# Regrouped silus, four-deep decay and transposed-state rings, and B's diagonal blocks by an AND in a selective-scan kernel

**Trace summary.** How to read it: one execution, slowest core, us unless ns; L and a number is a source line. 1 busy time by engine, 2 the same in 40 slices (tenths; PEclk the granted TensorE clock), 3 DMA queues, 4 the chain that set the end, 5 groups by cost and what they waited for, 6 DMA issues and landing times.

```text
span 3147.7 us, 61412 instructions; the slowest of 8 cores (3114.0 to 3147.7 us)
## 1 busy us (share of the span) xinstructions
PE 2272.5 (72%) x19847; PEld 1506.1 (48%) x20096; DVE 2451.6 (78%) x1337; ACT 2251.1 (72%) x2626; POOL 1825.7 (58%) x1416
## 2 busy tenths in 40 slices
PE   2667667777577777777657877777766888777768
PEld 2344444544354555555435544555534555455534
DVE  2777777788577888888758887888866888888866
ACT  4677677667477788778757787778846888788832
POOL 0743544444766555666695665665587666556552
PEclk9887887878789888998878998898887888989889
DMA  6578877765778778878858878787776788877774
GB/s 134 97 125 156 136 134 136 132 117 104 162 153 155 145 150 171 175 164 170 180 102 173 172 162 163 167 155 155 152 168 139 167 160 159 156 148 160 156 191 127
DMA packets 1113110, 474.21 MB, mean 151 GB/s; under 512 B 1049248, under 2 KB 1049504, under 8 KB 1112608
## 3 DMA queue, kind: packets, MB, share of 16 engines
q1 hardware_dynamic: 1090304, 394.17, 64.8%
q0 software_dynamic: 22496, 76.10, 10.0%
HBM read 207.74 MB, written 57.44 MB: 84 GB/s over the span
## 4 chain that ended last, share of the span: by engine, by line
ACT 27%; PE 23%; issue 17%; DVE 15%; DMA 11%; POOL 4%; SPq 2%; ACTq 1%; DVEq 0%; POOLq 0%
DVE hb L925 14%; PE pM_t L545 8%; DMA hT_c<-hb 4%; ACT dA_b L798 4%; ACT dA_a L798 4%; ACT dA_c L798 3%; ACT L798 3%; PE pY_t L530 3%; PE pX_b L510 3%; DMA hT_a<-hb 3%; ACT L761 2%; PE pY_t L538 2%; ACT L752 2%; ACT ut L761 2%; DMA xnT<-h_xnT 1%
## 5 line engine op out<-in xcount | busy, mean ns | idle before, releaser
L1035 POOL TENSOR_TENSOR hb<-hb,Cbc 128x1024 bf16<-128x1024 bf16 x256 | 544.5, 2128 | 177.8 <-DVE carry L932 122.0
L925 DVE TENSOR_TENSOR_SCAN hb<-dA_a,carry,pX_b 128x1024 bf16<-128x1024 f32 x128 | 298.7, 2333 | 105.5 <-ACT dA_a L798 60.6
L925 DVE TENSOR_TENSOR_SCAN hb<-dA_c,carry,pX_b 128x1024 bf16<-128x1024 f32 x128 | 298.6, 2333 | 95.9 <-ACT dA_c L798 57.6
L925 DVE TENSOR_TENSOR_SCAN hb<-dA_b,carry,pX_b 128x1024 bf16<-128x1024 f32 x128 | 298.6, 2333 | 87.2 <-ACT dA_b L798 51.8
L545 PE MATMUL pM_t<-xnT,wx 128*128 128x512 bf16 x961 | 309.7, 465 | 52.4 <-DMA xnT<-h_xnT 23.6
L925 DVE TENSOR_TENSOR_SCAN hb<-dA_a,carry,pX_a 128x1024 bf16<-128x1024 f32 x128 | 299.0, 2336 | 41.5 <-PE pX_a L510 15.6
L925 DVE TENSOR_TENSOR_SCAN hb<-dA_c,carry,pX_a 128x1024 bf16<-128x1024 f32 x128 | 298.9, 2335 | 40.0 <-DMA hT_c<-hb 15.2
L925 DVE TENSOR_TENSOR_SCAN hb<-dA_b,carry,pX_a 128x1024 bf16<-128x1024 f32 x128 | 299.1, 2336 | 30.0 <-PE pX_a L510 13.7
L510 PE MATMUL pX_b<-BD,dtuT_a 128*128 128x128 bf16 x2048 | 174.7, 234 | 170.6 <-DVE hb L925 170.6
L510 PE MATMUL pX_b<-BD,dtuT_b 128*128 128x128 bf16 x2048 | 175.1, 235 | 146.6 <-DVE hb L925 146.6
L545 PE MATMUL pM_t<-xnT,wz 128*128 128x512 bf16 x960 | 266.3, 412 | 11.8 <-ACT ff L813 7.3
(11 more groups left out here) (204 smaller groups left out, 6016.2 us busy)
## 6 DMA issues: line engine op xcount, KB each, us to landing
ygt<-h_yg SPq DMA_DIRECT2D x28, 512.0 KB, 4.8
xres<-x POOLq DMA_DIRECT2D x28, 512.0 KB, 7.7
wo_a<-h_WoU SPq DMA_DIRECT2D x25, 512.0 KB, 4.5
wo_b<-h_WoU SPq DMA_DIRECT2D x25, 512.0 KB, 5.5
wo_c<-h_WoU SPq DMA_DIRECT2D x25, 512.0 KB, 4.6
wo_d<-h_WoU SPq DMA_DIRECT2D x25, 512.0 KB, 4.5
wo_e<-h_WoU SPq DMA_DIRECT2D x25, 512.0 KB, 4.6
wo_f<-h_WoU SPq DMA_DIRECT2D x25, 512.0 KB, 4.3
```

Of the source, the lines that this page charges most:

```text
L925: vector.tensor_tensor_scan(out=hb[:, hb_of(g), :], data0=dA[g % 3][:], data1=pXt[g % 2][:], initial=first, op0=ALU.mult, op1=ALU.add).the ...
L1035: gpsimd.tensor_tensor(out=h, in0=h, in1=Cbc[:, k, :], op=ALU.mult).then_inc(gH, 1)
```

**Starting point.**

- median of 3 runs: 3147.52 us (3142.96 to 3199.62)
- span of the profiled execution: 3147.7 us; all cores 3114.0 to 3147.7
- PE busy: 2272.5 us, 72%
- VectorE busy: 2451.6 us, 78%
- ScalarE busy: 2251.1 us, 72%
- GpSimd busy: 1825.7 us, 58%
- DMA queue of the hardware kind: 64.8% of 16 engines' span
- granted TensorE clock, core 0: 0.869 of full speed

**Task.**

```
xn = layernorm(x)
x_s, z, B, C, dt = split(xn @ W_in.T)
x_s = silu(conv4(x_s) + conv_b)                 # along time, depthwise
dt  = softplus(dt @ W_dt.T + b_dt)
h_t = exp(dt_t * A) * h_(t-1) + dt_t * B_t * x_s_t   # 16 states a channel
y   = sum_n(h * C) + x_s * D
y   = y * silu(z)
attn = layernorm(xn + y @ W_out.T) * ln_g + ln_b
out = x + attn + (xn @ CB.T) * SCB / 127 + bias
```

**Change tried.**

- ScalarE's ring of decay tiles (dA) and the ring of transposed states (hT) have four buffers instead of three, and PE takes the transposed states one scan later; ut has two buffers. The scratch for dynamic DMA is set to 4096 bytes.
- The silu of z, the copy of Y out of PSUM and the silu of the convolution stand together in slot 5 (they were in slots 4 and 6); the convolution moves to slot 3 of PE. The four passes of softplus stand in slots 7, 8, 9 and 10 instead of two each in 8 and 9. The output's evacuations move from slots 0 and 1 to 1 and 2.
- BD is built on VectorE, one block after each scan of a window's last step, by a bitwise AND of a diagonal mask with pairs of B values as 32-bit integers; it was a multiply on GpSimd (VectorE for the first window). CD stays on GpSimd in other places of its list.
- PE's output products are spread over slots 11 to 15, the products with the kept states are in slots 7, 11, 15 and 2, and the load of the next window's xnT comes two slots earlier and in two halves.

```diff
-NH = 3
-LAG = 3
+NH = 4
+NE = 4
+LAG = 4
...
-    nc = bass.Bass("TRN2", target_bir_lowering=False)
+    nc = bass.Bass("TRN2", target_bir_lowering=False, dynamic_dma_scratch_size=4096)
...
+        Ct = [sb("Ct_a", [128, NTB, NT], BF16), sb("Ct_b", [128, NTB, NT], BF16)]
+        Bt = [sb("Bt_a", [128, NTB, NS, 2], BF16), sb("Bt_b", [128, NTB, NS, 2], BF16)]
+        diagm = sb("diagm", [128, 128], mybir.dt.int16)
...
-        ut = sb("ut", [128, T], BF16)
+        ut = [sb("ut_a", [128, T], BF16), sb("ut_b", [128, T], BF16)]
...
-        dA = [sb("dA_" + c, [128, T], F32) for c in "abc"]
+        dA = [sb("dA_" + c, [128, T], F32) for c in "abcd"]
         hb = sb("hb", [128, 5, T], BF16)
-        hT = [sb("hT_" + c, [128, NTB, 128], BF16) for c in "abc"]
...
-                    if n == 10 and p < NSTEP:
+                    if n == 10 and j == NJ - 2 and s >= 0 and w + 1 < NW:
+
+                        sync.wait_ge(pZ, 2 * s + 4)
+                        sync.wait_ge(qXS[1], 16 * NTB * (w + 1))
+                        for h in range(2):
+                            hs = slice(h * 512, (h + 1) * 512)
+                            ws = slice((w + 1) * T + h * 512, (w + 1) * T + (h + 1) * 512)
+                            sync.dma_start(out=xnT[:, :, hs], in_=h_xnT[:, :, ws]).then_inc(qXW[h], 16)
+                    if n == 11 and p < NSTEP:
...
-                    if n == 12 and j == NJ - 2 and s >= 0 and w + 1 < NW:
-
-                        sync.wait_ge(pZ, 2 * s + 4)
-                        sync.wait_ge(qXS[1], 16 * NTB * (w + 1))
-                        sync.dma_start(out=xnT[:], in_=h_xnT[:, :, (w + 1) * T:(w + 2) * T]).then_inc(qXW, 16)
...
-                    if w == 0:
-                        tensor.wait_ge(vBD, n + 1)
-                    else:
-                        tensor.wait_ge(gBD, (w - 1) * NS + n + 1)
+                    tensor.wait_ge(vBD, w * NS + n + 1)
...
+                        if kind1 == "x" and p1 >= NJ:
+                            tensor.wait_ge(qXW[1], 16 * (p1 // NJ))
                         project(kind1, p1, 1, range(0, 4))
                     if n == 2 and kind1 is not None:
                         project(kind1, p1, 1, range(4, 8))
 
-                    if more and n == 4:
+                    if more and n == 3:
...
-                    if more and n == 6:
+                    if more and n == 5:
...
+                    if i is not None and n == 12:
+                        evacuated(kind2, p2, 1)
+                        ln_small(i)
...
-                    if q is not None and n == 12:
...
-                    if q is not None and n in (11, 12, 13, 14):
-                        m0, m1 = {11: (0, 4), 12: (4, 10), 13: (10, 17), 14: (17, 24)}[n] if i is not None else {
-                            11: (0, 6), 12: (6, 12), 13: (12, 18), 14: (18, 24)}[n]
+                    if q is not None and n >= 11:
+                        m0, m1 = 5 * (n - 11), min(5 * (n - 10), 24)
                         half_tile(q, m0, m1)
                     if 0 <= 16 * s + n - LAG and not kept((n - LAG) % NS):
                         do_y(16 * s + n - LAG)
-                    if s >= 0 and n in (8, 13):
-                        do_y_kept(4 * s + (n - 8) // 5)
-                    if s >= 1 and n in (1, 2):
-                        do_y_kept(4 * s - 3 + n)
+                    if s >= 0 and n in (7, 11, 15):
+                        do_y_kept(4 * s + (n - 7) // 4)
+                    if s >= 1 and n == 2:
+                        do_y_kept(4 * s - 1)
...
-                scalar.copy(out=CB[wb][:, i % NTB, :], in_=ps[:, 128:156]).then_inc(aSM, 1)
+                scalar.copy(out=Ct[wb][:, i % NTB, :], in_=ps[:, 128:140])
+                scalar.copy(out=Bt[wb][:, i % NTB, :, :], in_=ps[:, 140:156].unsqueeze(2).to_broadcast([128, NS, 2])).then_inc(aSM, 1)
...
-                    if p >= 1:
-                        scalar.wait_ge(pY, NT * (p - 1) + 1)
-                        scalar.wait_ge(gDTU, p)
-                    scalar.activation(out=ut[:, hs], in_=pM[:, hs], func=AF.Silu,
+                    if p >= 2:
+                        scalar.wait_ge(pY, NT * (p - 2) + 1)
+                        scalar.wait_ge(gDTU, p - 1)
+                    scalar.activation(out=ut[p % 2][:, hs], in_=pM[:, hs], func=AF.Silu,
...
-                        if g >= 3:
-                            scalar.wait_ge(vS, g - 2)
-                        scalar.activation(out=dA[g % 3][:], in_=dt[s % 2][:], func=AF.Exp,
+                        if g >= NE:
+                            scalar.wait_ge(vS, g - NE + 1)
+                        scalar.activation(out=dA[g % NE][:], in_=dt[s % 2][:], func=AF.Exp,
                                           scale=A_neg[:, j * NS + n:j * NS + n + 1]).then_inc(aE, 1)
-                    if n in (0, 1) and qp is not None:
-
...
-                    if n == 4 and s >= 1:
...
+                    if n == 5 and kind1 == "x":
+                        take_x(p1, 0)
+                        take_x(p1, 1)
+                    if n == 5 and kind1 == "z":
+                        take_z(p1)
+                    if n == 5 and s >= 1:
                         scalar.wait_ge(pY, NT * s)
                         scalar.wait_ge(pYK, 4 * s)
...
-                    if n == 4 and kind1 == "x":
-                        take_x(p1, 0)
-                        take_x(p1, 1)
-                    if n == 4 and kind1 == "z":
-                        take_z(p1)
-                    if n == 6 and more:
+                    if n == 5 and more:
                         take_u(p)
-                    if n == 8 and more:
+                    if n == 7 and more:
...
+                    if n == 8 and more:
...
+                    if n == 10 and more:
...
-                    if n == 10 and t2 is not None:
+                    if n in (11, 12) and kind2 == "x":
+                        take_x(p2, n - 11)
...
-                    if n == 14 and ts is not None:
+                    if n == 13 and ts is not None:
                         ln_small(ts)
-                    if n == 13 and t2 is not None:
+                    if n == 14 and t2 is not None:
...
+            def build_BD(w, n):
+
+                mask = diagm[:].bitcast(mybir.dt.int32)
+                vector.tensor_tensor(out=BD[:, n, :, :].bitcast(mybir.dt.int32), in0=mask.unsqueeze(1).to_broadcast([128, NTB, 64]),
+                                     in1=Bt[w % 2][:, :, n, :].bitcast(mybir.dt.int32).to_broadcast([128, NTB, 64]),
+                                     op=ALU.bitwise_and).then_inc(vBD, 1)
...
+            vector.wait_ge(vM, 1)
             for n in range(NS):
-                vector.tensor_tensor(out=BD[:, n, :, :], in0=identb[:].unsqueeze(1).to_broadcast([128, NTB, 128]),
-                                     in1=CB[0][:, :, NT + n].unsqueeze(2).to_broadcast([128, NTB, 128]), op=ALU.mult).then_inc(vBD, 1)
+                build_BD(0, n)
...
-                if not kept(n) and tc >= NH:
-                    vector.wait_ge(qH[tc % NH], 16 * (tc // NH))
+                if not kept(n) and tc >= 3:
+                    vector.wait_ge(qH[(tc - 3) % NH], 16 * ((tc - 3) // NH + 1))
...
+                s, n = divmod(g, NS)
+                w, j = divmod(s, NJ)
+                if j == NJ - 1 and w + 1 < NW:
+                    if n == 0:
+                        vector.wait_ge(aSM, NTB * (w + 2))
+                    vector.wait_ge(pX, g + 1)
+                    build_BD(w + 1, n)
...
-            def build_BD(w, n):
-
-                gpsimd.wait_ge(pX, 16 * (NJ * w - 1) + n + 1)
-                gpsimd.tensor_tensor(out=BD[:, n, :, :], in0=identb[:].unsqueeze(1).to_broadcast([128, NTB, 128]),
-                                     in1=CB[w % 2][:, :, NT + n].unsqueeze(2).to_broadcast([128, NTB, 128]),
-                                     op=ALU.mult).then_inc(gBD, 1)
...
                 if s == 0:
-                    for n in range(NS):
-                        if not kept(n):
-                            build_CD(0, n)
+                    build(0, 0, NT)
...
-                if turn:
-                    build(w + 1, 0, 3)
...
+                if turn:
+                    build(w + 1, 0, 2)
                 if j == 0 and 1 <= s < NSTEP:
-                    build(w, 14, 20)
+                    build(w, 8, 9)
+                if 0 <= s < NSTEP:
+                    times_C(4 * s + 1)
...
-                    build(w + 1, 10, 14)
-                if 0 <= s < NSTEP:
-                    times_C(4 * s + 2)
+                    build(w + 1, 5, 8)
```

More of the change, by code:

```diff
@@ L75, in build_nc @@
             "aC", "aE", "aXS", "aU", "aDT", "aZ", "aYS", "aOA", "aOB", "aST", "aRS", "aSM", "aS2", "aR2", "aSQ", "aV", "aFR")]
[L76 to L81, removed]
+        vC, vS, vK, vTI, vXN, vBD, vR, vT2, vO, vM = [sem(n) for n in (
+            "vC", "vS", "vK", "vTI", "vXN", "vBD", "vR", "vT2", "vO", "vM")]
```

(114 more changed lines are left out.)

1 line of the change is left out of this document (removed).

**Effect.** Run time went down by 9.9%.

The changed kernel takes 2838.61 us (median, 2835.5 to 2877.12) against 3146.86 us: a ratio of 0.9011, 95% interval 0.898 to 0.9042, 308 us saved. The prediction was 2988 us with a range of 2910 to 3075; the direction held, the size did not: 159 us were forecast. Medians are of all executions of a kernel, while a ratio leaves out those in which the cores of one die ran at a lower clock and took some per cent longer.

The account below looks back on a forecast made before the run. VectorE's scans and their waits bound the kernel. Gains of 150 us (decay tiles), about 20 (turns) and perhaps 30 (transposed states, xnT), taken as 200, less 40 for new waits, leave 160: 2988 us, between 2910 and 3075.

Parts of the forecast that it names:

- What bounds the kernel: VectorE's 1024 scans of about 2.33 us, 2380 us; nearly all the rest is what they wait for.
- The waits for ScalarE's decay tiles: Scans' waits for ScalarE, 265 us, about 4 us a step; 150 us counted as won.
- softplus' spreading: On ScalarE, no slot takes much over a scan; part of the 150 us, no size of its own.
- The table loads: On ScalarE, two of four loads leave most steps: some 120 of 1.283 us, or 154 us.
- New waits on PE: 40 us taken off for new waits, PE and DMA queues being about three quarters busy.
- The turns: Three B and C rebuilds: 90 us extra idle, 50 us back, 33 us of ANDs, net about 20 us.
- The transposes: Transposed-state buffers and the earlier reload of xnT give perhaps 30 us more.
- The way to no gain that was named: Late convolution: grouped gaps outlast four buffers by 3 us, new transpose waits; near 3130 us; within 2% given 0.12.

**Why the prediction was wrong in size.**

**What bounds the kernel: right.** The prediction named VectorE's scans and what they wait for. The 308 us are VectorE's idle time, down by 337 us, less 29.5 us more of busy time.

**The waits for ScalarE's decay tiles: the mis-sized term, and the step that failed.** The prediction took 150 of 265 us as won, reasoning from fewer table loads and one more scan of lead (lead: how far ScalarE's finished tiles are ahead of the scans). The scans' waits for ScalarE fell by 247 us, to 17.6. What it overlooked stood in ScalarE's own row of the profile before: 232 us of idle time in front of Y's copy out of PSUM, in slot 4, waiting for PE's last product of the step before. That wait comes just ahead of the burst of silus and table loads, and ScalarE works in order, so whatever lead it had was spent there. **This is the main cause of the measured outcome:** the copy was moved behind z's silu, and ScalarE now enters the burst with the ring full. With the copy alone put back ahead of z's silu, the changed kernel took 3023.75 us instead of 2838.61, 185 us more. In the kernel before, a fourth decay buffer alone gave nothing (ratio 0.9997, interval 0.9974 to 1.002) while the wait in front of the copy grew from 232.4 to 399.4 us; the same buffer with z's silu and the copy in slot 5 gave 123 us. The later copy without the buffer was not tried in the kernel before. The 185 us are not all the old loss: up to 85 us of them is PE's convolution at half clock, which the kernel before did not have (405 ns a product there, 604 ns with the copy put back). The 123 us are the nearer measure of what the copy and the buffer are worth together from the old kernel.

**Which parts matter, and which don't.** Each was undone alone in the changed kernel: the copy's place 185 us, the fourth decay buffer 99 us, PE's convolution and dt projection one slot earlier 79 us, the two silus in one group 39 us; softplus spread over four slots 0 us, B's blocks on VectorE some tens of us of open size, and for the output products a cost was not shown. The first four alone come to 402 us, more than the 308 us saved: they are links of one chain and must not be summed. The prediction credited softplus' spreading with a share, and that was wrong. The fourth transposed-state buffer with PE's later taking of these states, the second ut buffer and the places of the products with the kept states were not undone singly.

**The table loads: right in number, small in worth.** Some 120 loads of 1.283 us went. Brought back by parting the two silus, they cost 39 us of the kernel, a quarter of their 154 us on ScalarE. The Trainium skill, ScalarE: Activation LUTs, What ACT_TABLE_LOAD costs, states about 1283 ns for each load; the trace agrees, with a mean of 1283 ns.

**New waits on PE: wrong in sign.** The prediction took 40 us off for new waits of the scans for PE and for transposes. The scans' waits for PE's X fell from 175.3 to 79.8 us. Of the 95.5 us, 60 fell in the six steps at the turns of the window (85.6 to 25.4 us), where PE had stood for B's blocks from GpSimd: with the blocks built on GpSimd again these waits were back at 92.7 us. The rest fell in the other steps; there no run singles out a cause. What can bring such waits back is lateness of ScalarE: with Y's copy put back ahead of z's silu, PE stood 225 us before its convolution, and the scans' waits for X rose to 284.9 us, with the amount of PE's work unchanged.

**The turns: right that they gain, too small.** The prediction put 20 us net on them (50 of 90 us, less 33 us for the new work of VectorE). Measured, the turns (the last step of a window and the first of the next) gave 60.5 us net; by the profiled run with B's blocks back on GpSimd, about 21 us of these are due to that move. It gained 67 us of waits for X and cost VectorE 68 us of ANDs, twice the 33 us forecast (1.4 us each and not 0.7), but it also spared the scans 14 us of waits for ScalarE at the turns. What made the rest was not tried by itself; C's blocks, the multiplies by C and xnT's load had all changed places there. PE's 23.6 us of waiting for xnT are gone.

**The transposes: wrong.** The prediction hoped for up to 30 us from the fourth transposed-state buffer and xnT's earlier load together. Waits of the scans for transposes rose from 89.5 to 102.7 us. By the code the buffer can't relieve that wait: a scan still waits for the transpose of three states before, since hb, which holds the scans' results, has three slots for such states, as before. This was read, not tried.

**The way to no gain that was named** had the convolution late, so that ScalarE's pause between two decay tiles, in which it does the silus and table loads, outlasts the four buffers. The danger was real, as the run with the convolution one slot later shows (79 us lost). In the changed kernel as it is, the convolution's silu waits 33.3 us for the convolution over the whole run.

**What to carry to other kernels.**

Before making a ring deeper, look at the producer's own waits: lead is spent at the first wait that the ring does not govern, and that is read in the producer's rows, not in the consumer's. Put such a wait behind work that is ready and as late as its consumers allow. In a list worked in order, an instruction of 1 us in the wrong place cost 185 us here, up to 85 of them by a slower clock on PE, while 120 table loads of 1.3 us in a place with lead cost 39 us.

**What the hardware showed that was not expected.**

**A wait for GpSimd inside a VectorE instruction.** The AND takes 0.68 us when GpSimd leaves it alone: in the run with B's blocks on GpSimd, the 16 ANDs of the first window took 682 to 693 ns, against 1219 ns for the multiply that made the same blocks before. In the changed kernel, where those at the turns stand among scans and GpSimd's multiplies, the mean of the 32 for windows 2 and 4 was 1290 ns, half of them still taking 0.71 us or less (durations as min/median/max ns; the row for windows 1 and 3 holds the first window's 16 too):

```profile
L919 DVE TENSOR_TENSOR BD<-diagm,Bt_a x32: 659/681/5420, 71.5 to 1433.2; 128x512 int32<-128x512 int32 x32
L919 DVE TENSOR_TENSOR BD<-diagm,Bt_b x32: 658/711/2617, 708.7 to 2109.2; 128x512 int32<-128x512 int32 x32
```

The long ones, in order of time at a turn of the changed kernel, and GpSimd beside them:

```profile
1406.68 2.23 DVE L919 TENSOR_TENSOR BD<-diagm,Bt_a 128x512 int32<-128x512 int32 x1
1408.83 2.33 DVE L941 TENSOR_TENSOR_SCAN hb<-dA_b,carry,pX_b 128x1024 bf16<-128x1024 f32 x1
1411.09 2.62 DVE L919 TENSOR_TENSOR BD<-diagm,Bt_a 128x512 int32<-128x512 int32 x1
...
1406.45 1.91 POOL L1031 TENSOR_TENSOR CD<-identb,Ct_a 128x1024 bf16<-128x1024 bf16 x1
...
1411.04 2.12 POOL L1148 TENSOR_TENSOR dtu<-dt_a,ut_a 128x1024 bf16<-128x1024 bf16 x1
```

Both ANDs began just after a GpSimd instruction and ended 0.55 us after its end (1406.45 + 1.91 = 1408.36 and 1406.68 + 2.23 = 1408.91; 1413.16 and 1413.71), as if they could start only then. The scan between them ran beside GpSimd in its usual 2.33 us. The Trainium skill, SBUF — State Buffer, in SBUF: two separate sides, states that VectorE's operations with two SBUF inputs and GpSimd's share a pair of ports that one of them holds for a whole instruction; by that rule the AND waits and the scan, one of whose tensors lies in PSUM, does not, and the trace agrees on both.

**PE's clock pays for the wait a second time.** With Y's copy put back ahead of z's silu in the changed kernel, PE stood before its convolution in 60 of the steps, 217 us in all, and the convolution then ran slowly. Two stretches of that run (busy us of PE, PE loads, VectorE, ScalarE, GpSimd, then granted clock, DMA share, GB/s):

```profile
1210.60:1214.50 3.90, 3.75 (x10) 2.68 (x11) 0.54 (x1) 1.18 (x3) 3.06 (x4) 0.50 1.07 231
...
1257.50:1262.00 4.50, 4.12 (x52) 2.91 (x49) 3.45 (x2) 4.39 (x5) 2.69 (x2) 1.00 0.17 49
```

The first holds a convolution before which PE had stood 3.87 us: the granted clock was 0.50, the level of 1.2 GHz, and its eight products took 3.75 us. The second lies behind another convolution and has 1.00, 2.4 GHz. In the changed kernel, where PE did not stand, the eight products took 2.11 us at a granted clock of 1.00. Over the run a product of the convolution took 604 ns on average against 410, and all of them 221.6 us against 136.8. So up to 85 us of the 185 us that this copy's place cost is PE's slower convolution, straight in the chain to the next scan. In the changed kernel the mean granted clock is 0.922 to 0.929 on the eight cores against 0.860 to 0.876 before.
